# Batch 0's output projection ahead of the last scan sum, and three more qkv steps and two state steps ahead of the first convolution chunk

**Trace summary.** How to read it: one execution, slowest core, us unless ns; L and a number is a source line. 1 busy time by engine, 2 the same in 40 slices (tenths; PEclk the granted TensorE clock), 3 DMA queues, 4 the chain that set the end, 5 groups by cost and what they waited for, 6 DMA issues and landing times.

```text
span 760.3 us, 25489 instructions
## 1 busy us (share of the span) xinstructions
PE 674.4 (89%) x11540; PEld 463.6 (61%) x11540; DVE 484.8 (64%) x400; ACT 411.4 (54%) x790; POOL 376.6 (50%) x143
## 2 busy tenths in 40 slices
PE   2799978899988998999999997996768999999997
PEld 1334334789977997778987886332335555555543
DVE  6698767599979998998999888127521111123344
ACT  1445789998767776777777752021532342453031
POOL 1000347699978987899898889210001322311000
PEclk9999999999999999999999999798878999999999
DMA  7950442400461105224210001500488996991102
GB/s 197 91 47 3 108 146 110 114 19 19 99 147 42 46 19 143 57 81 120 73 46 17 14 8 31 171 0 1 104 183 189 179 200 136 209 194 34 30 15 111
DMA packets 81236, 67.44 MB, mean 89 GB/s; under 512 B 36232, under 2 KB 65928, under 8 KB 81128
## 3 DMA queue, kind: packets, MB, share of 16 engines
q1 hardware_dynamic: 80168, 65.46, 38.8%
q10 hardware_dynamic: 960, 0.35, 0.2%
HBM read 47.15 MB, written 16.57 MB: 84 GB/s over the span
## 4 chain that ended last, share of the span: by engine, by line
PE 77%; DVE 8%; ACT 8%; issue 5%; DMA 1%; POOL 1%; SPq 0%; DVEq 0%; ACTq 0%; POOLq 0%
PE PS L1102 29%; PE PS L1214 9%; PE PS L1124 7%; PE PS L1297 5%; PE PS L986 5%; PE PS L1281 4%; PE PS L1268 3%; PE PS L1154 3%; PE PS L1121 2%; PE PS L1236 2%; PE PS L958 2%; PE PS L966 2%; PE PS L1194 1%; DMA X<-in_x 1%; PE PS L1020 1%
## 5 line engine op out<-in xcount | busy, mean ns | idle before, releaser
L544 POOL TENSOR_TENSOR X<-X,spare 128x2048 f32<-128x2048 f32 x32 | 146.7, 4585 | 18.2 <-DVE X L1523 8.6
L1102 PE MATMUL PS<-mid,arena 128*32 128x128 f32 x4096 | 138.1, 275 | 8.7 <-issue 7.6
L1102 PEld LDWEIGHTS PS<-mid,arena 128*32 128x32 f32 x4096 | 122.5, 111 | 21.1 <-issue 14.2
L1102 PE MATMUL PS<-WPR,arena 128*32 128x128 f32 x2048 | 129.8, 273 | 4.7 <-issue 2.8
L1102 PE MATMUL PS<-APROD,arena 128*32 128x128 f32 x2048 | 129.3, 273 | 3.5 <-issue 3.5
L1102 PEld LDWEIGHTS PS<-WPR,arena 128*32 128x32 f32 x2048 | 112.3, 110 | 16.8 <-issue 8.9
L1102 PEld LDWEIGHTS PS<-APROD,arena 128*32 128x32 f32 x2048 | 111.0, 110 | 4.8 <-issue 4.4
L792 ACT ACTIVATE arena<-arena,small 128x512 f32<-128x512 f32 (+1 forms) x150 | 99.5, 712 | 20.7 <-DVE X L1523 10.4
L544 POOL TENSOR_TENSOR WIN<-WIN,spare 128x2048 f32<-128x2048 f32 x16 | 73.3, 4579 | 12.4 <-DVE WIN L1523 10.8
L544 POOL TENSOR_TENSOR arena<-arena,spare 128x2048 f32<-128x2048 f32 x16 | 73.3, 4578 | 10.6 <-DVE arena L1523 5.7
L1214 PE MATMUL PS<-arena 128*64 128x256 f32 x576 | 69.0, 389 | 7.9 <-issue 7.9
(11 more groups left out here) (180 smaller groups left out, 1157.1 us busy)
## 6 DMA issues: line engine op xcount, KB each, us to landing
arena<-patch_rows SPq DMA_DIRECT2D x48, 324.0 KB, 6.0
arena<-dt_rows SPq DMA_DIRECT2D x56, 256.0 KB, 4.2
patch_rows<-arena SPq DMA_DIRECT2D x12, 648.0 KB, 5.3
X<-in_x SPq DMA_DIRECT2D x4, 1024.0 KB, 7.4
dt_rows<-arena SPq DMA_DIRECT2D x8, 512.0 KB, 2.6
spare<-c_rows SPq DMA_DIRECT2D x64, 64.0 KB, 2.1
tap_rows<-WPR SPq DMA_DIRECT2D x24, 88.0 KB, 7.6
small<-tap_rows SPq DMA_DIRECT2D x12, 176.0 KB, 6.0
```

Source lines behind the costliest of these rows:

```text
L544: pool.tensor_tensor(HB[s % 4], HB[s % 4], CROW[:, k % 2:k % 2 + 1, :].broadcast_to([P, QN, HALF]), ALU.mult).then_inc(S["g_rd"], 1)
L1102: mm = pe.matmul(PS[32 * n:32 * n + 32, 4 + i, j * P:(j + 1) * P], DXT[:, DT_ * b + g, 4 * h + j, 32 * i:32 * i + 32], DIAGB[k % 2][n][:, ...
```

**Old kernel.**

| | us |
|---|---|
| median of 3 runs | 759.31 |
| lowest to highest | 758.98 to 760.89 |
| the profiled execution, own time | 762.08 |
| its span | 760.3 |
| TensorE busy | 674.4 |
| VectorE busy | 484.8 |
| ScalarE busy | 411.4 |
| GpSimd busy | 376.6 |

**Reference program.**

```
x = x + ln(clip(out_proj(scan(...) * silu(z))))       # 512 inner channels, 16 states
v = group_norm(x)
qkv = Wqkv @ v                                        # 768 channels, per pixel
agg = grouped1x1(depthwise5x5(qkv))                   # the convolution
q, k, v = relu(q), relu(k), v  of [qkv, agg], 8 channels a head
out = (v k^T) q / (sum(k) q);  x = x + bn(Wproj @ out)
```

**Patch.** The first block of edits moves `out_proj(0, 0)` between the sums 30 and 31, into the pair 2, and lets it wait for batch 0's gates only. The second changes the order of the qkv steps, so that the first three are of batch 0, and puts qkv 2 to 6, the raw transposes of steps 3 and 4 and the states 0 and 1 ahead of chunk 0. PSUM pairs change with it, SyncE's order of stores and reads is written anew (the stores of q chunks 8 to 11 now stand behind the reads of n = 4), and later steps move up in `after`.

```diff
-MADE = ((0, 0), (1, 0), (0, 1), (1, 1), (2, 0), (2, 1), (3, 0), (3, 1), (4, 0), (4, 1), (5, 0), (5, 1))
+MADE = ((0, 0), (1, 0), (2, 0), (0, 1), (1, 1), (2, 1), (3, 0), (3, 1), (4, 0), (4, 1), (5, 0), (5, 1))
...
-        GN_PAIR = ((1, 0), (1, 3))
+        GN_PAIR = ((1, 0), (1, 1))
-        VAR_PAIR = ((1, 0), (1, 3))
-        OP_PAIR = ((0, 1), (3, 0))
+        VAR_PAIR = ((1, 0), (3, 3))
+        OP_PAIR = ((2, 3), (0, 1))
...
-            return (0, 1, 0, 3)[k] if k < 4 else 0
+            return k % 2 if k < 6 else 0
+        def pair_before(k):
+            return k - 2 if k <= 6 else k - 1
...
-            steps = {(0, 1): [("qkv", 4)], (0, 2): [("states", 0)], (0, 3): [("qkv", 5)],
-                     (1, 0): [("states", 1)], (1, 1): [("qkv", 6)], (1, 3): [("qkv", 7)],
-                     (2, 0): [("raw", 6)], (2, 1): [("states", 2), ("qkv", 8)], (2, 2): [("raw", 7), ("states", 3)], (2, 3): [("qkv", 9)],
-                     (3, 0): [("raw", 8)], (3, 1): [("qkv", 10)], (3, 2): [("raw", 9)], (3, 3): [("qkv", 11)],
+            steps = {(0, 0): [("raw", 6)], (0, 1): [("qkv", 7)], (0, 2): [("raw", 7)], (0, 3): [("qkv", 8)],
+                     (1, 0): [("raw", 8)], (1, 1): [("qkv", 9)], (1, 2): [("raw", 9)], (1, 3): [("qkv", 10)],
+                     (2, 1): [("states", 2), ("qkv", 11)], (2, 2): [("states", 3)],
...  (SyncE)
-            for k in range(4):
+            for k in (0, 1, 2, 3, 4, 5, 6):
                 store_patches(k)
-                take_patches(k, 0)
-                take_patches(k, 1)
+                if MADE[k][0] < 2:
+                    take_patches(k, 0)
+                    take_patches(k, 1)
                 if k == 0:
                     load_taps(1)
-            for n in range(QT - 2):
-                k = 2 * n + 4
-                store_patches(k)
-                take_patches(k, 0)
-                load_taps(n + 2)
-                store_patches(k + 1)
-                take_patches(k, 1)
-                take_patches(k + 1, 0)
-                take_patches(k + 1, 1)
-                if n == 1:
+            for n in range(2, QT):
+                one, two = MADE.index((n, 0)), MADE.index((n, 1))
+                take_patches(one, 0)
+                take_patches(two, 0)
+                load_taps(n)
+                if n < 5:
+                    store_patches(n * 2 + 3)
+                take_patches(one, 1)
+                take_patches(two, 1)
+                if n < 4:
+                    store_patches(n * 2 + 4)
+                if n == 4:
                     for j in range(CHUNKS):
                         store_q(2 * CHUNKS + j)
...  (TensorE, end of the scan)
-            for s in range(STEPS - 2, STEPS):
-                state_sum(s, 0)
-                state_sum(s, 1)
             def out_proj(b, m):
-                pe.wait_ge(S["y_rd"], BLOCKS * DT_)
+                pe.wait_ge(S["y_rd"], (BLOCKS if b else B) * DT_)
...
-            pe.wait_ge(S["scan_rd"], 2 * STEPS)
+            state_sum(STEPS - 2, 0)
+            state_sum(STEPS - 2, 1)
+            pe.wait_ge(S["scan_rd"], 2 * STEPS - 1)
             pe.wait_ge(S["ld_wo"], 16)
             out_proj(0, 0)
+            pe.wait_ge(S["scan_rd"], 2 * STEPS)
+            state_sum(STEPS - 1, 0)
+            state_sum(STEPS - 1, 1)
             out_proj(0, 1)
...  (TensorE, ahead of the chunks; ScalarE's list follows it)
             qkv(0)
             qkv(1)
-            for k in (0, 1):
+            raw_by_pixel(0, 0)
+            raw_by_pixel(0, 1)
+            qkv(2)
+            pe.wait_ge(S["pad_rd"], 8)
+            pe.wait_ge(S["raw_rd"], 2)
+            group_mean(3)
+            raw_by_pixel(1, 0)
+            raw_by_pixel(1, 1)
+            group_var(3)
+            qkv(3)
+            qkv(4)
+            states(0)
+            pe.wait_ge(S["inv_rd"], CT)
+            for m in range(CT):
+                mm = pe.matmul(bank(3, 1)[:, m * P:(m + 1) * P], INVB[:, m], IDENT, start=True, stop=True)
+            mm.then_inc(S["inv_ps"], 1)
+            for k in (3, 4):
                 raw_by_pixel(k, 0)
                 raw_by_pixel(k, 1)
-            pe.wait_ge(S["gn_rstd"], 3)
-            pe.wait_ge(S["ln_rstd"], 4)
-            group_mean(3)
-            group_var(3)
-            qkv(2)
-            qkv(3)
...
+            states(1)
+            qkv(5)
+            qkv(6)
```

More of the change, by code:

```diff
@@ L228, in to_pixels @@
         def to_pixels():
-            uses = [(k, half) for k in (0, 1, 2, 3) for half in range(2)]
+            uses = [(k, half) for k in (0, 1, 3, 4) for half in range(2)]
             for n in range(QT):
@@ L919, in _ @@
             take_qkv(1)
-            for k in (0, 1):
+            take_raw(0, 0)
+            take_raw(0, 1)
+            group_rstd(3)
+            take_raw(1, 0)
+            take_raw(1, 1)
+            take_qkv(2)
+            take_qkv(3)
+            take_qkv(4)
+            act.preload_act_table_set(LN_EXP)
+            for k in (3, 4):
                 take_raw(k, 0)
                 take_raw(k, 1)
[L923 to L929, removed]
+            take_qkv(5)
+            take_qkv(6)
             for n in range(QT):
@@ L1166, in _ @@
             pixel_mean(3, S["op_rd"], 4)
-            pe.wait_ge(S["ln_lnv"], 3)
             group_mean(2)
             group_var(2)
+            pe.wait_ge(S["ln_lnv"], 3)
             pixel_var(3)
@@ L1206, in conv @@
                 elif q == 0:
-                    pe.wait_ge(S["wpr_rd"], 1)
+                    pe.wait_ge(S["pad_rd"], 24)
                 for pp in range(2):
@@ L1225, in states @@
                 if s == 0:
-                    pe.wait_ge(S["raw_rd"], 4)
-                    pe.wait_ge(S["pad_rd"], 16)
+                    pe.wait_ge(S["ln_lnv"], 4)
+                elif s == 1:
+                    pe.wait_ge(S["wpr_rd"], 1)
                 elif s == 4 or s == 5:
@@ L1288, in qkv @@
                 pe.wait_ge(S["gn_out"], 4 + CT * (b + 1))
[L1289 to L1294, removed]
+                if k >= 2:
+                    pe.wait_ge(S["pad_rd"], 4 * pair_before(k) + 4)
+                    pe.wait_ge(S["raw_rd"], sum(i <= pair_before(k) for i in RAWS))
                 for c in range(2):
@@ L1629, in _ @@
                 dve.tensor_scalar(INVB[:, m], ONES, INV[:, m:m + 1], float(C), ALU.mult, ALU.mult).then_inc(S["inv_rd"], 1)
-            dve.wait_ge(S["inv_ps"], 1)
-            dve.tensor_tensor(WPR, WPR, bank(1, 0)[:, 0:C].unsqueeze(1).broadcast_to([P, 4, C]), ALU.mult).then_inc(S["wpr_rd"], 1)
             for b in range(B):
@@ L1634, in _ @@
                     dve.tensor_scalar(X[:, b, t], X[:, b, t], SHF[:, t:t + 1], None, ALU.add).then_inc(S["bn_rd"], 1)
+            take_states(0)
+            dve.wait_ge(S["inv_ps"], 1)
+            dve.tensor_tensor(WPR, WPR, bank(3, 1)[:, 0:C].unsqueeze(1).broadcast_to([P, 4, C]), ALU.mult).then_inc(S["wpr_rd"], 1)
+            take_states(1)
             dve.wait_ge(S["bn_rd"], 1 + B * CT)
```

**Effect.** New time over old: 0.9876, so faster.

The changed kernel took 750.06 us, median of 4 runs (746.26 to 751.63), against 759.61 for the kernel before (758.98 to 760.89): ratio 0.9876, 95% interval 0.9842 to 0.991, so 9.5 us less. The forecast was 747.8 with 743.0 to 752.0: the direction and nearly the size are right. Of the 11.5 us that were forecast, 2.0 did not come; the other 0.3 of the distance to 747.8 is the kernel before, whose median went from 759.31 to 759.61 with a fourth run. One run of e1_scan_end took 997.05 us at a mean granted clock of 0.653; it and its profile are left out of what follows.

The account below looks back on a forecast made before the run. TensorE, busy 89% of the span, bounds it through idle time and low clock. Gains of 8.7 at the scan end and 2.8 by chunk 16 sum to 11.5 us: profiled execution 750.6, median 2.8 below, 747.8; range 743.0 to 752.0.

Parts of the forecast that it names:

- What bounds the kernel: Whole kernel: TensorE, busy 89% of the span; the kernel is worth what TensorE idles and loses at the lower clock.
- Part 1: Scan end: projection ahead of sum 31 fills the waits and keeps the full clock; pixel_mean(2) comes 8.7 us earlier.
- the bound without the full clock: Scan-end projection: if the full clock is not held, some 2.8 us are lost and the gain is 5.9.
- Part 2: Up to the start of chunk 0: gaps filled, store 2 costs 2.5 us; chunk 0 at 575.5, 2.7 us later.
- Part 3: Chunks 0 to 11: pieces sum to 65.1 us, ending at 640.6, with three 0.8 us gaps and no late reads.
- Part 4: After chunk 11: q stores behind reads open a 7.8 us gap, low clock 1.7; chunk 16 gains 2.8 us.
- T: The end of chunk 11, forecast at 640.6 in the times of the trace of before.
- chunk 13 at T + 10.5: After chunk 12: start of chunk 13, once chunk 8's stores landed and chunk 11 was copied; otherwise T + 2.74.
- A: Between chunks 12 and 13: the new gap does not come, so 7.8 and 1.7 fall away; 738.3 us, chance 0.06.
- C: VectorE's copies of chunks 11 to 14: stores land one after the other; slower than before, 766.7 us, chance 0.04.
- B: Before and after chunk 0: store 2 costs 3.0, low clock, q stores at upper bound; only Part 1 left, 750.6, chance 0.16.
- upper bound T + 13.1: Start of chunk 13 if chunk 8's stores take 7.2 us to land, as such a store did behind six reads.

Follow-up runs that it names:

- e1_scan_end: The kernel before with the projection edit at the scan end alone; median of five runs 750.5 us, ratio 0.9886.
- e3: The changed kernel with the stores of q chunks 8 to 11 ahead of the second-half reads of n = 4, still behind the wait for chunk 11; 741.26 us.
- e4: As e3, without the added wait, each store issued when its chunk is copied; 737.99 us, ratio 0.9728.
- e5: The kernel of e1_scan_end once more, for a trace at the usual clock; one run, 751.42 us.
- e7: e6 with SyncE's stores 2 and 3 swapped, so store 2 comes behind the reads of step 3; one run, 744.83 us.
- e8: e7 with the stores of q chunk 8 ahead of the first-half reads of n = 4; 744.05 us, ratio 0.9801.
- e10: e9 with store 2 right behind store 3, both ahead of the reads of step 3; 736.4 us, ratio 0.9726.
- e2: The changed kernel with the scan end as before; 758.72 us, ratio 0.9986.
- e9: e8 without the swap of stores 2 and 3; 736.67 us, ratio 0.9712.
- e6: e4 with ScalarE's table load moved behind take_qkv(6); one run, 737.66 us.
- e11: e4 once more, beside e9 and e10; 738.46 us, ratio 0.9737.

**Why the prediction was right, and where it was off.**

**What bounds the kernel.** Right: the scan end's waits (e1) and the gap behind chunk 12 (e3, e4), opened or closed alone, moved the time by about their length and the low clock behind them (8.4 and 11.1 us in the traces, 8.4 to 8.7 and 11.2 to 12.1 by the runs).

**Part 1.** Right, 8.7 forecast. The traces have 8.4 (24.86 to 16.44), e1's median 8.4, its ratio 8.7. The 0.3 is the projection's 7.06 a half, where I had taken 6.87 from a later one. For the bound without the full clock I had put 2.8; 16.81 less twice 6.87 is 3.1, and sum 31 adds 1.0. The later loads of x cost nothing, as e5 shows.

**Part 2.** Right in sum. With the lead of 14.97 at qkv(0), chunk 0 came at 575.0 in the times of before, where I had 575.5: 2.2 us later, not 2.7. The two qkv took 8.54, in the range. Store 2 costs 1.5 to 2.2 and not 2.5 (e7, e8, e10), and TensorE, held by the table load as I had put it, was what set the start of chunk 0 in the changed kernel, and not the reads, by which I had put it. That the start came within 0.5 us of the forecast even so is in part luck: both were ready at nearly the same time.

**Part 3.** Right: chunk 0 to the end of chunk 11 is 65.3 us (560.04 to 625.35), forecast 65.1, with three gaps of 0.78 to 0.79.

**Part 4.** The mechanism is right: the wait, its place, what it waits for and that nothing else is late. Its size is what the forecast missed. By my sum the stores of chunk 8 had landed at T + 9.5; with T = 625.35 they landed at 636.9, T + 11.55. I had taken four reads for 10.66 less a store's 2.5, that is 8.2 us. But the store had cost less than that, and the last read was issued at 627.49 and down 7.4 later, 9.4 after the first was issued; the chunk's own 0.26 MB took 2.0 and not 1.3. The low clock behind the gap cost 2.0, not 1.7. The term "chunk 13 at T + 10.5" was T + 12.4. Chunk 0, 0.5 us earlier than forecast, took a part of this back. So the order brought 0.8 in the traces (15.76 - 14.97) and 0.2 to 1.1 in e2, where I had 2.8: these 2.0 us and the 0.3 of part 1 are what the gain lacks in the traces, 2.3, against 2.0 by the medians.

The gap has two causes, which e3 and e4 separate: standing behind reads that fill the DMA queue (7.0 us of the gap, 8.8 to 9.2 of time) and standing behind a wait for chunk 11 (2.1 us of the gap, 2.0 to 3.3 of time).

The rule of the Trainium skill that I had weighed ("DMA: Bandwidth & Descriptors", section "Queues, rings and completion order") says that completion is not in order over the DMAs of one issuer. It does not say that small ones get ahead; that was my reading, and by it chunk 13 would have started at T + 8.5. It started at T + 12.4. The four stores landed behind the last read and took 6.8 us, against 2.5 without the reads: here the small stores stay in line.

**Rivals.** A, without the gap, was put at 738.3; e4, where it is taken away but for 0.65 us, gave 738.0. C did not occur. B was put at 750.6, and the 750.06 measured is nearer to it than to the forecast, so the time alone does not separate the two; the trace does. Of B's three conditions one nearly came, the landing of the stores (chunk 13 at T + 12.4, upper bound T + 13.1). Store 2 cost less than 3.0, and TensorE was at the full clock ahead of chunk 0, which came 0.5 us earlier than forecast.

**What to carry to other kernels.**

When a transfer is moved behind others on one issuing queue, count three things: the wait that the queue stands in, the issue time of what is now ahead, and its transfer; here a buffer of three then held the matrix engine for 9.7 us. A gain from filled gaps can be given back by a single line of order in another engine's list, so look at what a reordered queue now puts last before looking at what it puts first. A gap of the matrix engine can cost more than its length: 2.0 us of low clock stood behind the 9.7 here, 1.7 behind one of 2.7, and none behind one of 0.65.

**What was not expected of the hardware.**

The same idle time does not always bring the same clock. In all traces TensorE idles 3.02 us ahead of pixel_mean(3) and 2.98 to 2.99 ahead of the group variance. The same 8 matmuls of pixel_mean(3) took 5.37 us in most executions and 3.67 in three (e8, e9, e10). Those of pixel_var(3) took 3.67 to 3.70 in the changed kernel, e2, e3, e8 and e10, 5.37 in e9, and 6.28 to 6.65 in the kernel before, e4, e5, e6, e7 and e11. The granted clock tells the two levels, 1.2 and 2.4 GHz, apart: from 509 to 511 us, within pixel_mean(3) in both, it is 0.50 in the changed kernel and 1.00 in e9. e7 and e8 are alike up to here, and from the start of pixel_mean(3) to qkv(0) they take 15.43 and 10.80 us: executions can differ by more than 4 us at this place alone. A kernel's spread (e4: 734.92 to 743.41) goes roughly with the mean clock (0.985 in the fastest execution, 0.974 in the slowest).

Shorter idle times brought the low level too. After 2.71 us in e3, chunk 13 took 4.50 for 2.81. After the 2.16 us ahead of qkv(3) and qkv(4), or of qkv(2) and qkv(3) in the old order, which every trace has, the 16 matmuls took 8.52 to 9.21 us, where 16 such matmuls take 7.03 at the full clock. In the changed kernel the granted clock is 1.00 until they start and 0.50 from 537 to 538.
